# Attention: in two of five ring slots ScalarE writes the rounded exponentials and GpSimd subtracts; value passes that need only the rounded part go first

## The chip, the cores and the metric

The program runs on one core of one Trainium2 chip. Its engines are TensorE (PE in the profile; PEld are its weight loads), VectorE (DVE), ScalarE (ACT), GpSimd (POOL) and SyncE (SP, which only issues DMAs here). The metric is the device time of one execution in microseconds, as the median of several; less is better.

## The reference

A one-block language model: a token mixer (four layers of convolution and a decaying scan), attention with a low-rank key/value projection, and an expert layer. Only the attention is touched. For each of 16 heads and 2 sequences of 2048 tokens:

```python
att = jnp.einsum('bqhd,bkhd->bhqk', q, k) * scale     # scale = 64 ** -0.5
att = jnp.where(causal, att, -jnp.inf)
att = jax.nn.softmax(att, axis=-1)
y = jnp.einsum('bhqk,bkhd->bqhd', att, v)
```

All of it is float32. The kernel keeps that precision on the faster matmul type fp32r, whose operands are rounded: a number x is written as hi + lo, with hi the rounded x and lo = x - hi, and a product is three passes, hi·hi, hi·lo and lo·hi.

## The kernel before

The program is a row of stages: token mixer, latent projection, attention (1016 to 3103 us of the profiled span), router, choice, experts. The attention does 32 jobs, one per head and sequence, which the code counts as `hh` 0 to 3 in eight rounds of a loop. A job has 40 steps (`NS`), one for each block of 512 queries and each 128 keys that causality lets in; the last four steps of a query block lie on the diagonal and are 512, 384, 256 and 128 columns wide.

One step of exponentials passes four engines. TensorE's `scores` puts a 128x512 tile in one of two PSUM banks (`ps_s`, `S_RING` = 2). ACT writes `e` = exp(scale·scores) to one of five ring slots (L1167, `E_RING` = 5). POOL rounds it, `e_hi` (L1079). The remainder `e_lo` = `e` - `e_hi` is taken by DVE in slots 0 to 3 (L1244) and by POOL in slot 4 (L1068). TensorE's `values` then makes three passes (L1279 v_hi·e_hi, L1280 v_hi·e_lo, L1281 v_lo·e_hi) after one wait on the remainder.

Each engine has its own queue, written out by hand, and works it strictly in order. In step s all engines handle these parts: scores and exp for step s+4 (`LAG` = 4), rounding for s+4, the remainder for s+3, values for s. Between them `weave` puts the preparation of the next job. TensorE computes the row maxima tiles `ps_max` (L1341, ring of three), and DVE reduces them (L1225), about one per step; ACT, DVE and POOL split the next q and k into hi and lo (`split`: ACT L1152 to L1154, DVE L1210 and L1213, POOL L1091), four times a job; every fourth maximum group is negated (L1237) and turned by TensorE (L1355). In jobs with odd `hh` the early steps also hold the q and k projections (L1308, L1311) that ACT drains, in even ones the v projection. The split of even jobs is in steps 0, 2, 4 and 6, that of odd jobs in steps 2, 5, 8 and 11.

TensorE writes scores to a bank again two steps later and waits for `e_ready` of the step before that; ACT writes a ring slot after the remainder of its last use is done; POOL writes `e_hi` after `pv_done` of its last use.

## Time and profile before

| | |
|---|---|
| median of 3 runs | 3640.78 us (3639.35 to 3646.89) |
| profiled execution, span | 3635.0 us, so 5.8 us less than the median |
| attention in it | 1016 to 3103 us, 2087 us, 1280 steps, 1.63 us a step |
| PE busy, whole span | 3213.2 us (88%) |
| DVE busy | 2857.0 us (79%) |
| ACT busy | 1659.6 us (46%) |
| POOL busy | 1880.8 us (52%) |
| granted clock of TensorE, mean | 0.951 |

The span runs from the first to the last instruction of one execution; the device time of a run holds a few microseconds around it. Busy shares are averages over stages with different limits. A matmul's end is modelled, so idle time of PE rows is the least that was lost; the rows of PEld, the weight loads ahead of the matmuls, show the same waits from the other side and a little longer. In the granted clock 1.00 is 2.4 GHz and 0.50 is 1.2 GHz. "Idle before, releaser" says what ended a wait. Each line number is one operation of the code printed above.

### The profile page before, as it was taken

Reading aid. Unit: us, or ns where it says so; the run is one execution under the profiler, and the core shown is the slowest. Engines: PE = TensorE matmul, PEld = TensorE weight load, DVE = VectorE, ACT = ScalarE, POOL = GpSimd, SP = SyncE. Lnnn points to the kernel's source line nnn. Section 1 sums busy time; section 2 is a strip of 40 time slices with the busy share of each in tenths; the row PEclk is TensorE's granted clock in tenths of the full one; section 3 lists DMA queues with packets and bytes.
Section 4 is the critical chain, followed back from the end, with each engine's and each line's share of the span. In section 5 each row is a group of like instructions: output and inputs, shape, how many; then the busy total and the mean of one; then the engine's idle time right before and its main releaser. Section 6 shows DMA issues by size and latency. Waiting matters only on the chain. (4 is left out here: it accounts for less than half of the span.)

```text
span 3635.0 us, 60300 instructions
## 1 busy us (share of the span) xinstructions
PE 3213.2 (88%) x15538; PEld 2267.8 (62%) x15538; DVE 2857.0 (79%) x5139; ACT 1659.6 (46%) x3015; POOL 1880.8 (52%) x2359
## 2 busy tenths in 40 slices
PE   6898999999589999999999999999999999785487
PEld 4666766666366666666666666666666666464376
DVE  6988888988588778878878778788778888565754
ACT  4444444444245545555555555545555555100054
POOL 3546455544345656656656566556566667201044
PEclk9999999999899999999999999999999999897589
DMA  3000000000100000000000000000000000441044
GB/s 119 21 7 24 1 25 6 12 1 1 62 6 13 10 10 12 9 12 11 9 12 12 9 11 11 11 9 11 11 11 11 10 8 12 148 152 41 8 136 99
DMA packets 66735, 100.28 MB, mean 28 GB/s; under 512 B 12112, under 2 KB 44112, under 8 KB 66128
## 3 DMA queue, kind: packets, MB, share of 16 engines
q1 hardware_dynamic: 48208, 74.11, 6.7%
q0 software_dynamic: 7680, 12.59, 1.7%
q10 hardware_dynamic: 10496, 9.51, 0.8%
q8 instruction: 146, 2.39, 0.3%
q14 instruction: 205, 1.68, 0.2%
HBM read 62.37 MB, written 33.82 MB: 26 GB/s over the span
## 5 line engine op out<-in xcount | busy, mean ns | idle before, releaser
L1079 POOL TENSOR_SCALAR at_e_hi<-at_e 128x512 fp32r<-128x512 f32 (+3 forms) x1280 | 827.7, 652 | 713.7 <-ACT at_e L1167 560.4
L1167 ACT ACTIVATE at_e<-at_ps_s 128x512 f32<-128x512 f32 (+3 forms) x1280 | 672.8, 530 | 639.3 <-PE at_ps_s L1266 325.1
L1225 DVE TENSOR_REDUCE at_part_max<-at_ps_max 128x1 f32<-128x512 f32 (+3 forms) x1280 | 754.1, 602 | 156.6 <-PE at_ps_max L1344 83.5
L1244 DVE TENSOR_TENSOR at_e_lo<-at_e,at_e_hi 128x512 fp32r<-128x512 f32 (+3 forms) x1024 | 719.0, 709 | 47.5 <-POOL at_e_hi L1079 42.5
L1341 PE MATMUL at_ps_max<-at_k_hh,at_q_hl 128*128 128x512 f32 (+3 forms) x1280 | 536.7, 434 | 70.7 <-DVE at_part_max L1225 48.6
L1279 PE MATMUL at_ps_o<-at_e_hi,at_v_hi 128*66 128x512 f32 (+3 forms) x1280 | 497.8, 389 | 11.8 <-DVE at_e_lo L1244 10.2
L1264 PE MATMUL at_ps_s<-at_q_hl,at_k_hh 128*128 128x512 f32 (+3 forms) x1280 | 481.3, 376 | 27.6 <-issue 22.1
L1266 PE MATMUL at_ps_s<-at_q_hm,at_k_lo 128*128 128x512 f32 (+3 forms) x1280 | 474.6, 371 | 0.0
L1281 PE MATMUL at_ps_o<-at_e_hi,at_v_lo 128*66 128x512 f32 (+3 forms) x1280 | 468.0, 366 | 0.0
L1280 PE MATMUL at_ps_o<-at_e_lo,at_v_hi 128*66 128x512 f32 (+3 forms) x1280 | 466.9, 365 | 0.0
L1068 POOL TENSOR_TENSOR at_e_lo<-at_e,at_e_hi 128x512 fp32r<-128x512 f32 (+2 forms) x256 | 335.3, 1310 | 47.2 <-POOL at_e_hi L1079 38.0
L428 DVE SCALAR_TENSOR_TENSOR tm_u<-tm_xin,tm_conv_w,tm_u 128x512 f32<-128x512 f32 x384 | 318.3, 849 | 44.8 <-ACT tm_xin L329 35.6
L1341 PEld LDWEIGHTS at_ps_max<-at_k_hh,at_q_hl 128*128 128x128 f32 x1280 | 250.4, 197 | 163.5 <-DVE at_part_max L1225 75.2
L1264 PEld LDWEIGHTS at_ps_s<-at_q_hl,at_k_hh 128*128 128x128 f32 x1280 | 246.8, 193 | 133.0 <-issue 26.0
L1266 PEld LDWEIGHTS at_ps_s<-at_q_hm,at_k_lo 128*128 128x128 f32 x1280 | 246.6, 193 | 39.5
L577 PE MATMUL tm_ring_a<-tm_x_hi,tm_w_in_hi 128*128 128x512 f32 x512 | 220.9, 431 | 45.5 <-DVE tm_x_lo L490 26.0
L609 PE MATMUL tm_ring_d<-tm_w_out,tm_u 128*128 128x256 f32 x1024 | 232.4, 384 | 7.8 <-POOL tm_u L307 7.6
L1281 PEld LDWEIGHTS at_ps_o<-at_e_hi,at_v_lo 128*66 128x66 f32 x1280 | 177.8, 139 | 91.9 <-issue 2.6
L1280 PEld LDWEIGHTS at_ps_o<-at_e_lo,at_v_hi 128*66 128x66 f32 x1280 | 179.7, 140 | 72.8 <-issue 10.5
L609 PEld LDWEIGHTS tm_ring_d<-tm_w_out,tm_u 128*128 128x128 f32 x1024 | 195.3, 192 | 40.6 <-POOL tm_u L307 9.8
L1279 PEld LDWEIGHTS at_ps_o<-at_e_hi,at_v_hi 128*66 128x66 f32 x1280 | 184.7, 144 | 52.4 <-DVE at_e_lo L1244 25.8
L282 POOL TENSOR_TENSOR tm_rstd<-tm_var_eps,tm_minus_half 128x4 f32<-128x4 f32 x32 | 33.6, 1050 | 336.7 <-DVE tm_var_eps L467 336.6
(262 smaller groups left out, 5856.8 us busy)
## 6 DMA issues: line engine op xcount, KB each, us to landing
attention_t<-at_o_sb SPq DMA_DIRECT2D x128, 128.0 KB
ro_o_slab<-attention_t SPq DMA_DIRECT2D x8, 2048.0 KB, 11.1
ex_w_up<-in_w_up SPq DMA_DIRECT2D x8, 768.0 KB, 4.1
ex_w_dn<-in_w_dn SPq DMA_DIRECT2D x8, 768.0 KB, 6.0
tm_done<-in_w_in SPq DMA_DIRECT2D x8, 512.0 KB, 5.1
h_mixed<-tm_done SPq DMA_DIRECT2D x8, 512.0 KB, 2.8
la_rows<-h_mixed SPq DMA_DIRECT2D x8, 512.0 KB, 4.5
ro_rows<-h_mixed SPq DMA_DIRECT2D x8, 512.0 KB, 5.3
```

The lines of the kernel that those rows point to most:

```text
L609: mm = pe.matmul(ring_d[n % D_RING][:, j, :], y[:, c, t * P:(t + 1) * P], w_out[:, l, c, :], start=(c == 0), stop=(c == IC - 1))
L1068: pool.tensor_tensor(e_lo[sn % E_RING][:, off:], e[sn % E_RING][:, off:], e_hi[sn % E_RING][:, off:].bitcast(F32), ALU.subtract).then_inc( ...
L1079: pool.tensor_scalar(e_hi[sn % E_RING][:, off:], e[sn % E_RING][:, off:], 1.0, 1.0, ALU.mult, ALU.mult).then_inc(e_rounded.sem, 1)
L1167: act.activation(e[sn % E_RING][:, off:], ps_s[sn % S_RING][:, off:], ACT.Exp, scale=SCALE).then_inc(e_ready.sem, 1)
L1225: dve.tensor_reduce(part_max[:, i, u:u + 1], ps_max[n % MAX_RING][:, 0:w], AX.X, ALU.max).then_inc(max_read.sem, 1)
L1244: dve.tensor_tensor(e_lo[sn % E_RING][:, off:], e[sn % E_RING][:, off:], e_hi[sn % E_RING][:, off:].bitcast(F32), ALU.subtract).then_inc(e ...
L1264: pe.matmul(out[:, off:], k_hh[h][:, keys], q_hl[h][:, queries], start=True, stop=False)
L1266: mm = pe.matmul(out[:, off:], k_lo[h][:, keys], q_hm[h][:, queries], start=False, stop=not diagonal)
L1279: pe.matmul(out[:, off:], v_hi[b][:, kc, h, :], e_hi[i][:, off:], start=(kc == 0), stop=False)
L1280: pe.matmul(out[:, off:], v_hi[b][:, kc, h, :], e_lo[i][:, off:], start=False, stop=False)
L1281: pe.matmul(out[:, off:], v_lo[b][:, kc, h, :], e_hi[i][:, off:], start=False, stop=(s in ENDS)).then_inc(pv_done.sem, 1)
L1341: mm = pe.matmul(out[:, 0:w], q_hl[hn][:, i * P:(i + 1) * P], k_hh[hn][:, u * QB:u * QB + w], start=True, stop=not diagonal)
```

## The change

`ACT_ROUNDS` = (1, 3) and `POOL_SPLITS` = (1, 3). In ring slots 1 and 3 ACT runs the exponential a second time from the same PSUM bank and writes it as fp32r, that is `e_hi`; POOL then computes `e_lo`. In slots 0, 2 and 4 POOL rounds as before and DVE subtracts. `values` waits first for `e_hi` alone, runs v_lo·e_hi and v_hi·e_hi, then waits for `e_lo` and runs v_hi·e_lo. In slots 1 and 3 the PSUM bank is free for the next scores only after the second exponential (`scores_free`).

```diff
+    ACT_ROUNDS, POOL_SPLITS = (1, 3), (1, 3)
...
+        def rounded(g, s):
+            if s % E_RING in ACT_ROUNDS:
+                return e_rounded_act.sem, e_rounded_act.done(g, so_far(s, ACT_ROUNDS))
+            return e_rounded_pool.sem, e_rounded_pool.done(g, s + 1 - so_far(s, ACT_ROUNDS))
+        def scores_free(g, s):
+            if s % E_RING in ACT_ROUNDS:
+                return rounded(g, s)
+            return e_ready.sem, e_ready.done(g, s + 1)
...
 # GpSimd
-                    if (more if on else runs) and sn % E_RING == E_RING - 1:
+                    if (more if on else runs) and sn % E_RING in POOL_SPLITS:
...
-                        pool.wait_ge(e_rounded.sem, e_rounded.done(g + on, sn + 1))
+                        pool.wait_ge(e_ready.sem, e_ready.done(g + on, sn + 1))
+                        pool.wait_ge(pv_done.sem, pv_done.done(g + on, sn + 1 - E_RING))
+                        pool.wait_ge(*rounded(g + on, sn))
...
-                    if (more if on else runs):
+                    if (more if on else runs) and sn % E_RING not in ACT_ROUNDS:
...
 # ScalarE
                         act.activation(e[sn % E_RING][:, off:], ps_s[sn % S_RING][:, off:], ACT.Exp,
                                        scale=SCALE).then_inc(e_ready.sem, 1)
+                        if sn % E_RING in ACT_ROUNDS:
+                            act.wait_ge(pv_done.sem, pv_done.done(g + on, sn + 1 - E_RING))
+                            act.activation(e_hi[sn % E_RING][:, off:], ps_s[sn % S_RING][:, off:], ACT.Exp,
+                                           scale=SCALE).then_inc(e_rounded_act.sem, 1)
...
 # VectorE
-                    if (more if on else runs) and sn % E_RING < E_RING - 1:
+                    if (more if on else runs) and sn % E_RING not in POOL_SPLITS:
...
 # TensorE
-                pe.wait_ge(e_ready.sem, e_ready.done(g, s + 1 - S_RING))
+                pe.wait_ge(*scores_free(g, s - S_RING))
...
+                pe.wait_ge(*rounded(g, s))
+                pe.matmul(out[:, off:], v_lo[b][:, kc, h, :], e_hi[i][:, off:], start=(kc == 0), stop=False)
+                pe.matmul(out[:, off:], v_hi[b][:, kc, h, :], e_hi[i][:, off:], start=False, stop=False)
                 pe.wait_ge(*split_done(g, s))
-                pe.matmul(out[:, off:], v_hi[b][:, kc, h, :], e_hi[i][:, off:], start=(kc == 0), stop=False)
-                pe.matmul(out[:, off:], v_hi[b][:, kc, h, :], e_lo[i][:, off:], start=False, stop=False)
-                pe.matmul(out[:, off:], v_lo[b][:, kc, h, :], e_hi[i][:, off:], start=False,
+                pe.matmul(out[:, off:], v_hi[b][:, kc, h, :], e_lo[i][:, off:], start=False,
                           stop=(s in ENDS)).then_inc(pv_done.sem, 1)
```

The change shifts line numbers by 20 to 26. The first place is ScalarE's queue in a job with `hh` = 0, steps 4 and 5: the third split of q and k (L1152 to L1154), then the exponentials of steps 8 (slot 3) and 9 (slot 4). Before:

```order
L1151 REGISTER_ALU [waits at_pv_done]
L1152 ACTIVATE at_q_hl<-at_q_raw 64x512 [waits at_proj_drained]
L1153 ACTIVATE at_k_hh<-at_k_raw 64x512
L1154 ACTIVATE at_k_hh<-at_k_raw 64x512
L1164 REGISTER_ALU
L1166 REGISTER_ALU [waits at_s_full]
L1167 ACTIVATE at_e<-at_ps_s 128x512 [waits at_e_split_dve]
L1164 REGISTER_ALU
L1166 REGISTER_ALU [waits at_s_full]
L1167 ACTIVATE at_e<-at_ps_s 128x384 [waits at_e_split_pool]
```

After:

```order
L1172 REGISTER_ALU [waits at_pv_done]
L1173 ACTIVATE at_q_hl<-at_q_raw 64x512 [waits at_proj_drained]
L1174 ACTIVATE at_k_hh<-at_k_raw 64x512
L1175 ACTIVATE at_k_hh<-at_k_raw 64x512
L1185 REGISTER_ALU
L1187 REGISTER_ALU [waits at_s_full]
L1188 ACTIVATE at_e<-at_ps_s 128x512 [waits at_e_split_pool]
L1192 ACTIVATE at_e_hi<-at_ps_s 128x512 [waits at_pv_done]
L1185 REGISTER_ALU
L1187 REGISTER_ALU [waits at_s_full]
L1188 ACTIVATE at_e<-at_ps_s 128x384 [waits at_e_split_dve]
```

A second exponential, into `at_e_hi`, now stands between the exponentials of steps 8 and 9; the next split of q and k comes one instruction later.

The second place is VectorE's queue in the same job, steps 4 to 6: the maxima reductions (`at_part_max`), the remainders `at_e_lo` of steps 7 and 8 in the old order, and the fourth split (`at_q_hl`, `at_k_lo`). Before:

```order
L1224 REGISTER_ALU
L1225 TENSOR_REDUCE at_part_max<-at_ps_max 128x1 [waits at_max_full]
L1243 REGISTER_ALU
L1244 TENSOR_TENSOR at_e_lo<-at_e,at_e_hi 128x512 [waits at_e_rounded]
L1224 REGISTER_ALU
L1225 TENSOR_REDUCE at_part_max<-at_ps_max 128x1 [waits at_max_full]
L1243 REGISTER_ALU
L1244 TENSOR_TENSOR at_e_lo<-at_e,at_e_hi 128x512 [waits at_e_rounded]
L1209 REGISTER_ALU [waits at_pv_done]
L1210 TENSOR_TENSOR at_q_hl<-at_q_raw,at_q_hl 64x512 [waits at_q_hi]
L1213 TENSOR_TENSOR at_k_lo<-at_k_raw,at_k_hh 64x512 [waits at_k_hi]
```

After:

```order
L1250 TENSOR_REDUCE at_part_max<-at_ps_max 128x1 [waits at_max_full]
L1268 REGISTER_ALU
L1269 TENSOR_TENSOR at_e_lo<-at_e,at_e_hi 128x512 [waits at_e_rounded_pool]
L1249 REGISTER_ALU
L1250 TENSOR_REDUCE at_part_max<-at_ps_max 128x1 [waits at_max_full]
L1234 REGISTER_ALU [waits at_pv_done]
L1235 TENSOR_TENSOR at_q_hl<-at_q_raw,at_q_hl 64x512 [waits at_q_hi]
L1238 TENSOR_TENSOR at_k_lo<-at_k_raw,at_k_hh 64x512 [waits at_k_hi]
L1249 REGISTER_ALU
L1250 TENSOR_REDUCE at_part_max<-at_ps_max 128x1 [waits at_max_full]
L1268 REGISTER_ALU
L1269 TENSOR_TENSOR at_e_lo<-at_e,at_e_hi 128x384 [waits at_e_rounded_pool]
```

The remainder of step 8 is gone from between the two maxima and the split, and that of step 9 (384 columns, slot 4), which GpSimd took before, stands behind them.

## Rows read from the trace of the kernel before

**Rows 1.** Busy us of each engine in four stretches (A:B length), granted clock, DMA
```profile
core 0: us, PE busy (x) PEld busy (x) DVE busy (x) ACT busy (x) POOL busy (x), PEclk, DMA share, GB/s
1016.00:3103.00 2087.00, 1966.72 (x10005) 1327.99 (x10004) 1692.45 (x2963) 1100.50 (x2086) 1290.37 (x1720) 0.98 0.04 10
1950.97:1971.50 20.53, 16.40 (x80) 10.94 (x79) 17.52 (x32) 13.86 (x27) 13.20 (x18) 0.92 0.10 24
1955.50:1959.50 4.00, 4.00 (x18) 2.88 (x16) 2.74 (x5) 2.56 (x6) 3.35 (x5) 0.57 0.05 12
1998.00:2008.00 10.00, 10.00 (x48) 6.79 (x46) 9.04 (x15) 4.19 (x7) 7.66 (x10) 1.00 0.01 2
```

**Rows 2.** Waits of TensorE's matmuls in 1016 to 3103: us, times, longest
```profile
PE at_ps_max L1341 <- DVE at_part_max L1225: 46.7, 70, 1.6
...
PE at_ps_m L1355 <- DVE at_minus_max L1237: 13.0, 16, 0.9
...
PE at_ps_o L1279 <- DVE at_e_lo L1244: 10.2, 21, 1.1
```

**Rows 3.** Waits of its weight loads, same stretch
```profile
PEld at_ps_max L1341 <- DVE at_part_max L1225: 70.5, 91, 1.7
...
PEld at_ps_o L1279 <- DVE at_e_lo L1244: 25.8, 62, 1.5
...
PEld at_ps_s L1264 <- ACT at_e L1167: 19.4, 30, 0.7
...
PEld at_ps_m L1355 <- DVE at_minus_max L1237: 17.4, 14, 1.3
```

**Rows 4.** Groups by shape, same stretch: busy us, mean ns, idle before
```profile
L1079 POOL TENSOR_SCALAR at_e_hi<-at_e 128x512 fp32r<-128x512 f32 x896 | 638.4, 719 | 517.1 <-ACT at_e L1167 398.2 <-PE at_ps_o L1281 103.5 <-POOL at_q_hm L1091 8.4
...
L1244 DVE TENSOR_TENSOR at_e_lo<-at_e,at_e_hi 128x512 fp32r<-128x512 f32 x704 | 572.6, 815 | 38.6 <-POOL at_e_hi L1079 36.5
...
L1167 ACT ACTIVATE at_e<-at_ps_s 128x512 f32<-128x512 f32 x896 | 529.7, 594 | 442.2 <-PE at_ps_s L1266 325.1 <-PE at_ps_s L1268 84.0 <-DVE at_e_lo L1244 30.3
...
L1068 POOL TENSOR_TENSOR at_e_lo<-at_e,at_e_hi 128x512 fp32r<-128x512 f32 x192 | 283.0, 1474 | 34.0 <-POOL at_e_hi L1079 29.2 <-POOL at_q_hm L1091 4.5 <-PE at_ps_o L1281 0.2
...
L1213 DVE TENSOR_TENSOR at_k_lo<-at_k_raw,at_k_hh 64x512 fp32r<-64x512 f32 x124 | 114.4, 923 | 3.9
...
L1210 DVE TENSOR_TENSOR at_q_hl<-at_q_raw,at_q_hl 64x512 fp32r<-64x512 f32 x124 | 109.2, 881 | 115.4 <-ACT at_q_hl L1152 112.8
```

**Rows 5.** Timeline of TensorE, 1954 to 1966: start, us, instruction, [idle before]
```profile
1954.70 0.32 PE L1341 MATMUL at_ps_max<-at_k_hh,at_q_hl 128*128 128x128 f32 x1 [1.88 <-DVE at_k_lo L1213]
...
1965.00 0.38 PE L1341 MATMUL at_ps_max<-at_k_hh,at_q_hl 128*128 128x256 f32 x1 [0.80 <-DVE at_part_max L1225]
...
1965.72 0.44 PE L1279 MATMUL at_ps_o<-at_e_hi,at_v_hi 128*66 128x512 f32 x1 [0.27 <-DVE at_e_lo L1244]
```

**Rows 6.** Timeline of ScalarE (ACT) from 1950.9
```profile
1951.59 0.28 ACT L1167 ACTIVATE at_e<-at_ps_s 128x128 f32<-128x128 f32 x1
...
1961.78 0.95 ACT L1167 ACTIVATE at_e<-at_ps_s 128x512 f32<-128x512 f32 x2
...
1962.75 0.63 ACT L1152 ACTIVATE at_q_hl<-at_q_raw 64x512 fp32r<-64x512 f32 x1
```

**Rows 7.** Timeline of ScalarE from 1890.5
```profile
1891.08 0.59 ACT L1167 ACTIVATE at_e<-at_ps_s 128x512 f32<-128x512 f32 x1
1891.69 0.63 ACT L1152 ACTIVATE at_q_hl<-at_q_raw 64x512 fp32r<-64x512 f32 x1
```

**Rows 8.** Timeline of VectorE (DVE) from 1950.5
```profile
1961.38 1.11 DVE L1244 TENSOR_TENSOR at_e_lo<-at_e,at_e_hi 128x512 fp32r<-128x512 f32 x1
...
1964.98 0.69 DVE L1244 TENSOR_TENSOR at_e_lo<-at_e,at_e_hi 128x512 fp32r<-128x512 f32 x1
...
1965.79 0.79 DVE L1244 TENSOR_TENSOR at_e_lo<-at_e,at_e_hi 128x512 fp32r<-128x512 f32 x1
...
1966.61 1.39 DVE L1210 TENSOR_TENSOR at_q_hl<-at_q_raw,at_q_hl 64x512 fp32r<-64x512 f32 x1
```

**Rows 9.** Timeline of GpSimd (POOL) from 1956
```profile
1966.22 1.23 POOL L1068 TENSOR_TENSOR at_e_lo<-at_e,at_e_hi 128x384 fp32r<-128x384 f32 x1 [0.18 <-POOL at_e_hi L1079]
```

More of the change, by code:

```diff
@@ L847, in build_attention @@
     S_RING, E_RING, O_RING, MAX_RING = 2, 5, 2, 3
+    ACT_ROUNDS, POOL_SPLITS = (1, 3), (1, 3)
+    TURNS = NS // E_RING
     assert NS % E_RING == 0 and NS % S_RING == 0 and NQB % O_RING == 0 and LAG < E_RING
@@ L921, in build_attention @@
         e_ready = steps("at_e_ready", NS)
-        e_rounded = steps("at_e_rounded", NS)
+        e_rounded_act = steps("at_e_rounded_act", TURNS * len(ACT_ROUNDS))
+        e_rounded_pool = steps("at_e_rounded_pool", TURNS * (E_RING - len(ACT_ROUNDS)))
         rounding_begun = sem("at_rounding_begun")
-        e_split_dve = steps("at_e_split_dve", NS - NS // E_RING)
-        e_split_pool = steps("at_e_split_pool", NS // E_RING)
+        e_split_dve = steps("at_e_split_dve", TURNS * (E_RING - len(POOL_SPLITS)))
+        e_split_pool = steps("at_e_split_pool", TURNS * len(POOL_SPLITS))
         pv_done = steps("at_pv_done", NS, 600)
@@ L933, in build_attention, with so_far @@
         block = ctx.enter_context(nc.Block())
+        def so_far(s, slots):
+            return s // E_RING * len(slots) + sum(1 for x in slots if x <= s % E_RING)
         def split_done(g, s):
-            turn, slot = divmod(s, E_RING)
-            if slot == E_RING - 1:
-                return e_split_pool.sem, e_split_pool.done(g, turn + 1)
-            return e_split_dve.sem, e_split_dve.done(g, (E_RING - 1) * turn + slot + 1)
+            if s % E_RING in POOL_SPLITS:
+                return e_split_pool.sem, e_split_pool.done(g, so_far(s, POOL_SPLITS))
+            return e_split_dve.sem, e_split_dve.done(g, s + 1 - so_far(s, POOL_SPLITS))
+        def rounded(g, s):
[6 more added lines that the diff above has]
+            return e_ready.sem, e_ready.done(g, s + 1)
         def projects_values(hh, rnd, runs):
@@ L1037, in _ @@
         def _(pool):
-            start(pool, [q_hi2, e_rounded, e_split_pool, v_rounded])
+            start(pool, [q_hi2, e_rounded_pool, e_split_pool, v_rounded])
             pool.memset(ident_f[:], 0.0).then_inc(zeroed, 1)
@@ L1085, in job @@
                             on, sn = ahead(s, LAG)
-                            pool.wait_ge(e_rounded.sem, e_rounded.done(g + on, sn + 1))
+                            pool.wait_ge(e_rounded_pool.sem,
+                                         e_rounded_pool.done(g + on, sn + 1 - so_far(sn, ACT_ROUNDS)))
                             on, sn = ahead(s, LAG - 1)
-                            pool.wait_ge(e_split_pool.sem, e_split_pool.done(g + on, (sn + 1) // E_RING))
+                            pool.wait_ge(e_split_pool.sem, e_split_pool.done(g + on, so_far(sn, POOL_SPLITS)))
                             pool.wait_ge(q_hi.sem, q_hi.done(g + 1, c + 1))
@@ L1106, in _ @@
         def _(act):
-            start(act, [proj_drained, v_drained, turned_drained, q_hi, k_hi, k_dup, e_ready, o_copied])
+            start(act, [proj_drained, v_drained, turned_drained, q_hi, k_hi, k_dup, e_ready, e_rounded_act, o_copied])
             act.wait_ge(masks_set, 5)
```

4 lines of the change are left out of this document (2 added, 2 removed).

## The prediction

> **What bounds the kernel now.** I read the stretches first, then the waits of TensorE, then one job in order of time. The attention is 2087 us of the 3635 us span; nothing else is touched. TensorE is busy 1966.72 us of it and DVE 1692.45, ACT and POOL far less [rows 1]. The averages hide two regimes. In 1998 to 2008, the last part of a job, TensorE is busy 10.00 of 10.00 us at clock 1.00; DVE has 9.04, POOL 7.66, ACT 4.19 [rows 1]. There no change on another engine can save anything, and the pass count of TensorE stays as it is. In 1950.97 to 1971.5, the first eleven steps of an even job, TensorE is busy only 16.40 of 20.53 us while DVE has 17.52 and ACT 13.86 [rows 1]. So the time to be won lies in stalls of TensorE early in a job, and the question is which of its waits end on DVE and which on ACT.
>
> The waits answer: TensorE's matmuls wait on DVE's maxima 46.7 us, on the negated maxima 13.0 and on the remainders 10.2 [rows 2], together 69.9. Seen from the weight loads the same three are 70.5, 17.4 and 25.8 [rows 3], together 113.7. I take the middle, 92 us, as what DVE's lateness costs; the two views are its bounds. ACT's exponentials cost the weight loads 19.4 us [rows 3].
>
> One even job shows the mechanism. The maximum at 1965.00 stands idle 0.80 us for DVE, and the value pass at 1965.72 another 0.27 [rows 5]. DVE was late because it had the remainder of step 6 (1.11 us) at 1961.38, that of step 7 at 1964.98 and that of step 8 (0.79 us) at 1965.79 between the maxima [rows 8].
>
> **The change part by part.**
>
> *DVE* loses the remainders of slots 1 and 3 and gets that of slot 4: from 1024 to 768. Of the 704 of full width that took 572.6 us [rows 4] a quarter is 143 us, in a stretch where it is busy 1692.45. In the job above it loses just the two of steps 6 and 8, 1.11 + 0.79 = 1.90 us, and gains the 384-column one of step 9. The stalls of 0.80 and 0.27 us should go.
>
> *POOL* per five full steps: before 5 x 0.719 + 1.474 = 5.07 us, now 3 x 0.719 + 2 x 1.474 = 5.11 us [rows 4], while five average steps (2087 us / 1280 = 1.63 each) last 8.15. No change of load. But a subtraction (1.474) now stands ahead of the rounding of slots 2 and 4 (before: of slot 0), and it starts only after ACT's second exponential. Behind it wait POOL's own roundings and, through them, DVE's remainder of slots 2 and 4 and whatever maximum is queued behind that. The remainder is needed three steps after it is queued, 3 x 1.63 = 4.9 us, so I cost this at nothing; if the cover fails, a blocked DVE costs TensorE up to 1.474 - 0.719 = 0.75 us where it happens.
>
> *Contention between DVE and POOL.* DVE's remainders last 0.69 us when undisturbed and 815 ns on average; q and k remainders 881 and 923 ns [rows 4, 8]. The excess is 704 x 0.125 + 124 x 0.19 + 124 x 0.23 = 140 us. The worst pair is DVE's 1.39 us beside POOL's 1.23 us subtraction [rows 8, 9]. If all of that excess came from the 256 subtractions of POOL, doubling them would add 140 us and eat the 143; if all came from its roundings, removing 512 of 1280 would save 56. I take the middle of -56 and +140, about 40 lost: DVE gains some 100 us of time, not 143. The Trainium skill (SBUF — State Buffer, "SBUF: two separate sides") says that the port pair which DVE shares with GpSimd is locked for a whole instruction when DVE reads two SBUF operands, and the loser waits fully. The pair 1.39 beside 1.23 agrees with waiting in one go, since the operation takes 0.69 without it. Pushed to its end that rule is the third rival below.
>
> *ACT* gets 512 more exponentials of 594 ns at full width [rows 4]: per five steps 7 x 0.594 = 4.16 us instead of 2.97 of 8.15. As a whole that fits; it hurts where ACT has no gap. Three such places can be read.
> (a) Even jobs, step 5: the weight load at 1962.41 waited for the exponential already; ACT ran the exponentials of steps 8 and 9 back to back at 1961.78 and then the next split at 1962.75 without a gap [rows 6]. Slot 3's second exponential lands on TensorE's release of the bank: 16 x 0.594 = 9.5 us.
> (b) Odd jobs, step 2: the exponential of step 6 (slot 1) at 1891.08 is followed at once by the first split at 1891.69 [rows 7], which DVE and then TensorE's first maximum wait for: 16 x 0.594 = 9.5 us.
> (c) Even jobs, step 0: before the first split ACT has the exponential of step 3, 128 columns, 0.28 us [rows 6]; the second of it delays the split, and TensorE stands 1.88 us for that chain at 1954.70 [rows 5]. 16 x 0.28 = 4.5 us.
> I allow one more such place in every second job, where a narrow diagonal step leaves ACT less time before the bank is wanted: 9.5 us. Sum 33 us. The bounds are 0 (all is hidden in later stalls that vanish anyway) and four full second exponentials in the early steps of every job, 32 x 4 x 0.594 = 76 us.
>
> *Value passes.* Two passes now need only `e_hi`; a late remainder has two passes (about 0.4 us) more. This is part of the 10.2 to 25.8 us above and helps to hold POOL's slower remainders. The additional wait on TensorE's queue is one that is nearly always met; it costs nothing. The second exponential's wait for `pv_done` is met by the time the scores are there, since TensorE runs the value passes of step s-1 before the scores of step s+4.
>
> **The sum.** Relief: of 92 us I count 80%, 74 us, because DVE keeps its other work and some stalls come again one step later (bounds: 30% of 69.9 = 21, all of 113.7). Cost on ACT: 33 us (0 to 76). 74 - 33 = 41 us less: span 3635.0 - 41 = 3594, and with the 5.8 us around it 3600. The ends are 3640.8 - 113.7 = 3527 and 3640.8 - 21 + 76 = 3696, neither likely. The clock is left out of the sum: in 1955.5 to 1959.5, right after TensorE's idle 1.88 us, it is granted 0.57, near 1.2 GHz [rows 1, 5]. Since the change leaves that stall, it should leave the dip.
>
> **The rivals.**
> 1. *More than expected.* All DVE stalls go, and ACT's additions fall into time that TensorE no longer needs: 3640.8 - 92 + 9.5 = 3558. For it: DVE loses exactly the instructions between late maxima. Against: (a) and (b) are chains without a gap.
> 2. *Stalls only move.* TensorE is full in the late steps, and the early stalls pass from DVE to the chain ACT, DVE, TensorE of the splits (DVE waited 112.8 us for ACT's q [rows 4]). Relief 40, cost 36: 3637, no change. Against: the stall at 1965.00 hangs on DVE's own queue.
> 3. *POOL and DVE in each other's way.* Each of the 256 added subtractions holds up a two-operand operation of DVE as the worst pair did, 1.39 - 0.69 = 0.70 us: 179 us against the 143 saved. DVE gains nothing, the stalls stay, and ACT's 33 us are added: 3674. This decides once a subtraction costs DVE over 0.56 us on average. Against: the whole excess now is 140 us over 256 subtractions, 0.55 each even if roundings cause none. The port lock of the Trainium skill's page SBUF — State Buffer, told above, would bring this about.
> 4. *ACT becomes the bound of the early steps*: the slower side. All four second exponentials of the first steps, in every job, land on TensorE (76 us), and of the relief only half the smaller view, 35 us, comes: 3682. It decides where the gaps of ACT are under 0.6 us a step. Against: over all its steps ACT is busy 1100.50 of 2087 us [rows 1], and before full-width exponentials it waited 442.2 us, mostly for TensorE [rows 4].
>
> **How the numbers follow.** Forecast (3575 to 3625) 0.56; rival 1 0.18; rival 2 0.12; rival 3 0.05; rival 4 0.09. The likeliest gives 3600. For 8 in 10 the range goes from rival 1, a little lower since both its terms have ends beyond, to somewhat above no change: 3545 to 3648. A measurement of this kernel can tell about 0.2%, 7 us, from no change. Forecast and rival 1 are faster, 0.74, and of rival 2 a sixth, 0.76; same 0.09; slower 0.15.
>
> **What would show it.** DVE's busy time in the attention down by about 100 us (143 less contention), ACT's up by some 270, POOL's about level, all with TensorE's passes unchanged. TensorE's waits on DVE (maxima, negated maxima, remainders) under a third of 69.9 and 113.7. The mean of DVE's full-width remainder between 0.75 and 0.95 us; above 1.1 speaks for rival 3. A new wait of the scores on ACT of some 25 to 35 us beside the 19.4; above 80 speaks for rival 4. The late steps stay at 10.00 busy in 10.00 us. The prediction is wrong if the attention still takes over 2080 us, or if DVE's waits for POOL's rounding grow well past the 36.5 us [rows 4].

## The result: faster by half a per cent, a little under half of what was forecast

| | before | changed |
|---|---|---|
| median of 4 runs each | 3643.84 us (3639.35 to 3647.16) | 3624.66 us (3620.34 to 3629.56) |
| ratio to before | 1 | 0.9951 [0.9939, 0.9964] |
| span of the profiled execution | 3635.0 us | 3624.6 us |
| PE, DVE, ACT, POOL busy, us | 3213.2, 2857.0, 1659.6, 1880.8 | 3212.7, 2759.3, 1851.2, 1812.1 |

The change gives 19 us; 41 were forecast. The time lies in the range (3545 to 3648), on the right side of no change, and at the very edge of the likeliest case's own 3575 to 3625. The two profiled spans differ by 10.4 us only. From the first score matmul to the last value pass the two executions take 2081.1 and 2063.7 us, 17.4 less, and the rest of the program, which the change does not touch, took 1553.9 in the one and 1560.9 in the other. The verdict goes by the medians, and what is compared below is averaged over the jobs of one execution each.

The busy times of DVE (98 us less) and ACT (192 more) moved as announced in direction; POOL, announced as about level, has 69 less. These are the stretches of the changed kernel that answer to [rows 1]: nearly the whole attention, the first eleven steps of the same even job, and ten microseconds late in it.

```profile
core 0: us, PE busy (x) PEld busy (x) DVE busy (x) ACT busy (x) POOL busy (x), PEclk, DMA share, GB/s
1012.00:3092.00 2080.00, 1961.49 (x10048) 1318.61 (x10048) 1606.24 (x2725) 1295.82 (x2604) 1226.33 (x1467) 0.99 0.04 11
1947.37:1965.95 18.58, 15.28 (x80) 9.79 (x79) 15.78 (x28) 15.41 (x32) 11.93 (x15) 1.00 0.10 26
1994.00:2004.00 10.00, 10.00 (x50) 6.75 (x49) 7.46 (x13) 5.86 (x12) 7.45 (x8) 1.00 0.01 2
```

The early stretch is 18.58 us long instead of 20.53; the late one is full as before. So relief came. The waits show what else did. After a line of DVE's own, those of the matmuls (PE) and the weight loads (PEld), with us, times and longest:

```profile
DVE at_e_lo L1269 <- POOL at_e_hi L1099: 94.5, 66, 4.4
...
PEld at_ps_max L1367 <- DVE at_part_max L1250: 45.0, 88, 2.0
...
PEld at_ps_m L1381 <- DVE at_minus_max L1262: 36.8, 42, 1.3
PEld at_ps_s L1289 <- ACT at_e_hi L1192: 35.8, 84, 1.2
PE at_ps_m L1381 <- DVE at_minus_max L1262: 31.4, 48, 1.0
...
PE at_ps_max L1367 <- DVE at_part_max L1250: 17.9, 35, 1.6
...
PEld at_ps_s L1289 <- ACT at_e L1188: 11.2, 17, 0.7
PEld at_ps_o L1307 <- DVE at_e_lo L1269: 11.2, 23, 0.6
```

Beside [rows 2, 3]: the waits for maxima fell from 46.7 to 17.9 us (matmuls) and from 70.5 to 45.0 (weight loads), those for remainders from 25.8 to 11.2. The waits for the **negated maxima rose**, from 13.0 to 31.4 and from 17.4 to 36.8, and 16 waits became 48. Nothing in the change touches that operation. Its group in the changed kernel, by shape, with those of the exponentials, the remainders and POOL's work (busy us, mean ns, idle before):

```profile
L1188 ACT ACTIVATE at_e<-at_ps_s 128x512 f32<-128x512 f32 x896 | 531.7, 594 | 325.2 <-PE at_ps_s L1291 225.3 <-PE at_ps_s L1293 97.0
L1269 DVE TENSOR_TENSOR at_e_lo<-at_e,at_e_hi 128x512 fp32r<-128x512 f32 x576 | 489.2, 850 | 97.5 <-POOL at_e_hi L1099 92.0 <-issue 3.4
L1088 POOL TENSOR_TENSOR at_e_lo<-at_e,at_e_hi 128x512 fp32r<-128x512 f32 x320 | 446.2, 1394 | 266.4 <-ACT at_e_hi L1192 224.9 <-PE at_ps_o L1307 25.4 <-POOL at_q_hm L1112 12.6
L1099 POOL TENSOR_SCALAR at_e_hi<-at_e 128x512 fp32r<-128x512 f32 x576 | 398.9, 695 | 357.4 <-ACT at_e L1188 256.9 <-PE at_ps_o L1307 92.9 <-POOL at_q_hm L1112 4.9
...
L1192 ACT ACTIVATE at_e_hi<-at_ps_s 128x512 fp32r<-128x512 f32 x320 | 189.0, 591 | 0.0
...
L1262 DVE TENSOR_SCALAR at_minus_max<-at_row_max 128x4 fp32r<-128x4 f32 x252 | 84.1, 379 | 6.9
...
L1256 DVE TENSOR_REDUCE at_row_max<-at_part_max 128x4 f32<-128x16 f32 x126 | 21.4, 170 | 4.3
```

And the negation and the reduction ahead of it in the kernel before:

```profile
L1237 DVE TENSOR_SCALAR at_minus_max<-at_row_max 128x4 fp32r<-128x4 f32 x252 | 44.6, 224 | 6.9
...
L1231 DVE TENSOR_REDUCE at_row_max<-at_part_max 128x4 f32<-128x16 f32 x126 | 21.4, 170 | 4.3
```

The negation (L1262, before L1237), 128x4 elements, two to a block of maxima, went from 224 to 379 ns on average, while the reduction `at_row_max` right ahead of it, hardly larger, kept its 170 ns. The median negation takes 0.17 us in either kernel.

One place shows why. It is the last step but one of a job, the same in both kernels. In the changed kernel, first the timeline of DVE (start, us, instruction, idle before):

```profile
1945.70 0.17 DVE L1256 TENSOR_REDUCE at_row_max<-at_part_max 128x4 f32<-128x16 f32 x1
1945.90 0.93 DVE L1262 TENSOR_SCALAR at_minus_max<-at_row_max 128x4 fp32r<-128x4 f32 x2
```

POOL's timeline in the same stretch:

```profile
1945.74 0.99 POOL L1088 TENSOR_TENSOR at_e_lo<-at_e,at_e_hi 128x384 fp32r<-128x384 f32 x1 [0.89 <-ACT at_e_hi L1192]
```

And TensorE's, the turn of the negated maxima and the next job's first scores:

```profile
1946.89 0.46 PE L1381 MATMUL at_ps_m<-at_ident_r,at_minus_max 128*66 128x128 f32 x4 [0.53 <-DVE at_minus_max L1262]
...
1947.37 0.46 PE L1289 MATMUL at_ps_s<-at_q_hl,at_k_hh 128*128 128x512 f32 x1
```

The same place in the kernel before, DVE:

```profile
1949.98 0.17 DVE L1231 TENSOR_REDUCE at_row_max<-at_part_max 128x4 f32<-128x16 f32 x1
1950.18 0.24 DVE L1237 TENSOR_SCALAR at_minus_max<-at_row_max 128x4 fp32r<-128x4 f32 x2
```

POOL there:

```profile
1949.73 0.51 POOL L1079 TENSOR_SCALAR at_e_hi<-at_e 128x384 fp32r<-128x384 f32 x1 [0.69 <-ACT at_e L1167]
1950.81 0.48 POOL L1079 TENSOR_SCALAR at_e_hi<-at_e 128x256 fp32r<-128x256 f32 x1 [0.57 <-ACT at_e L1167]
```

And TensorE's turn, with no idle time before it:

```profile
1950.48 0.46 PE L1355 MATMUL at_ps_m<-at_ident_r,at_minus_max 128*66 128x128 f32 x4
```

Before, the two negations take 0.24 us together, as one rounding of POOL ends (1950.24) and well before the next (1950.81). Changed, they take 0.93, and they end (1946.83) just when POOL's new subtraction of slot 1, from 1945.74 for 0.99 us, is over (1946.73). TensorE then stands 0.53 us before the turn of the negated maxima, and the scores behind it, the first of the next job (1947.37), are late too.

To see this in every job I measured steps: the time from one step's first score matmul to the next step's, averaged over the even and over the odd jobs of the trace. Left out are the last job, which prepares no other, and of step 39 the six at the end of a round of four jobs in which TensorE waits several us more for nothing that the profile shows (4.55 us on average before, 5.31 in the changed kernel, so those six are 0.76 longer). The steps that moved by over 0.15 us, in us:

| step | before | changed | turn first | negate | ACT only | what stands there |
|---|---|---|---|---|---|---|
| even 7 | 3.34 | 2.18 | 2.16 | 1.79 | 2.31 | maxima, remainders, and the clock |
| even 8 | 1.85 | 1.43 | 1.49 | 1.43 | 1.43 | TensorE's clock, see below |
| even 9 | 2.16 | 1.69 | 1.67 | 2.06 | 2.46 | maxima, remainders |
| even 23 | 1.90 | 1.09 | 1.09 | 1.09 | 1.52 | the same |
| even 2, 6 together | 3.15 | 2.69 | 2.74 | 2.69 | 2.80 | step 2 the clock, step 6 maxima |
| odd 17, 18 together | 4.16 | 3.18 | 3.17 | 3.22 | 3.55 | the same |
| even 0 | 1.40 | 1.67 | 1.56 | 1.61 | 1.52 | the clock |
| even 5 | 1.61 | 2.04 | 2.02 | 2.04 | 2.10 | scores wait for the bank |
| odd 3 | 3.08 | 3.25 | 3.25 | 3.26 | 3.36 | ACT ahead of the first split |
| odd 23 | 0.94 | 1.32 | 1.32 | 1.32 | 1.32 | narrow step, bank |
| **even 39** | 0.76 | 1.46 | 0.76 | 0.68 | 0.76 | negation, turn |
| **odd 39** | 0.74 | 1.43 | 0.73 | 0.68 | 0.74 | negation, turn |
| even 14 | 1.38 | 1.75 | 1.70 | 1.53 | 1.38 | negation, turn |
| odd 6 | 3.00 | 3.31 | 3.32 | 3.31 | 3.00 | q remainder beside POOL |
| all 40, even | 64.58 | 62.96 | 62.33 | 61.59 | 63.13 | |
| all 40, odd | 65.25 | 65.79 | 65.09 | 64.94 | 65.14 | |

(The last three columns are kernels of the next section.) Times 16 jobs of each kind, with the small gains of even 1 and odd 16: the gains are 4.5 x 16 = 72 us, ACT's three places (even 5, odd 3, odd 23) cost 0.98 x 16 = 16, even 0 costs 0.27 x 16 = 4, and the last four, which no term of the sum held, 2.07 x 16 = 33. Together 19 us less.

A part of the 72 us is not shorter stalls but TensorE's clock. In the attention of the kernel before, 21 stretches, 85 us in all, are at 0.50 (1.2 GHz); in the changed kernel 10, of 48 us. Half of TensorE's busy time in them is the most that they can have cost: 41.0 us before, 20.5 changed. Seven of the 16 even jobs have such a stretch in steps 7 to 9 before, none in the changed kernel; one of them, before (step 7 to 2628.66, then step 8):

```profile
2624.00:2628.00 4.00, 1.51 (x9) 1.04 (x8) 3.91 (x6) 1.65 (x5) 3.13 (x5) 1.00 0.00 0
2628.00:2632.00 4.00, 4.00 (x12) 2.68 (x11) 3.88 (x7) 0.60 (x1) 1.63 (x4) 0.57 0.00 0
```

The same steps of that job in the changed kernel:

```profile
2616.00:2620.00 4.00, 3.06 (x15) 1.89 (x14) 3.88 (x6) 1.91 (x6) 2.84 (x5) 1.00 0.00 0
2620.00:2624.00 4.00, 3.69 (x21) 2.45 (x19) 3.94 (x8) 2.04 (x5) 2.17 (x3) 1.00 0.00 0
```

In step 7 TensorE waits 1.54 and 0.95 us for DVE before, and then runs at half clock; changed, it waits 0.94 us and stays at full clock. Taking only those jobs in which a step is at full clock throughout, even 8 takes 1.38 us before (9 jobs) and 1.43 changed (16), even 2 takes 1.07 in both (4 and 10), even 0 takes 1.23 and 1.22 (11 and 9), and even 7 takes 2.51 and 2.18 (9 and 16). So even 8 and even 2 are the clock alone, and even 0 is no cost of ACT. For steps 7 to 9 together the bound is 16 us before and nothing changed: up to 16 of the 72 us. For the other three kernels of the table the bound over the whole attention is 23.5, 18.4 and 21.2 us, beside the 20.5 of the changed one, so what sets them apart from it is hardly the clock.

### The profile page after: what moved, and what is told of

It is laid out like the page before. It is cut to its first block and busy times, and to the rows that moved or that the text cites. A ratio compares the mean times of both kernels' runs of the same rounds, so it can differ in the third digit from the quotient of the medians.

```text
span 3624.6 us, 60480 instructions
## 1 busy us (share of the span) xinstructions
PE 3212.7 (89%) x15538; PEld 2263.5 (62%) x15538; DVE 2759.3 (76%) x4883; ACT 1851.2 (51%) x3527; POOL 1812.1 (50%) x2103
## 5 line engine op out<-in xcount | busy, mean ns | idle before, releaser
L1088 POOL TENSOR_TENSOR at_e_lo<-at_e,at_e_hi 128x512 fp32r<-128x512 f32 (+3 forms) x512 | 597.3, 1167 | 435.1 <-ACT at_e_hi L1192 367.1
L1099 POOL TENSOR_SCALAR at_e_hi<-at_e 128x512 fp32r<-128x512 f32 (+3 forms) x768 | 507.5, 663 | 380.7 <-ACT at_e L1188 273.1
L1269 DVE TENSOR_TENSOR at_e_lo<-at_e,at_e_hi 128x512 fp32r<-128x512 f32 (+3 forms) x768 | 574.8, 752 | 100.6 <-POOL at_e_hi L1099 94.5
L1367 PE MATMUL at_ps_max<-at_k_hh,at_q_hl 128*128 128x512 f32 (+3 forms) x1280 | 526.7, 427 | 42.4 <-DVE at_part_max L1250 19.2
L1304 PE MATMUL at_ps_o<-at_e_hi,at_v_lo 128*66 128x512 f32 (+3 forms) x1280 | 492.2, 385 | 0.0
L1305 PE MATMUL at_ps_o<-at_e_hi,at_v_hi 128*66 128x512 f32 (+3 forms) x1280 | 463.4, 362 | 0.0
L1289 PEld LDWEIGHTS at_ps_s<-at_q_hl,at_k_hh 128*128 128x128 f32 x1280 | 243.9, 191 | 155.8 <-ACT at_e_hi L1192 35.8
L1192 ACT ACTIVATE at_e_hi<-at_ps_s 128x512 fp32r<-128x512 f32 (+3 forms) x512 | 258.4, 505 | 0.0
L1307 PEld LDWEIGHTS at_ps_o<-at_e_lo,at_v_hi 128*66 128x66 f32 x1280 | 176.3, 138 | 100.9 <-DVE at_e_lo L1269 11.2
L579 PE MATMUL tm_ring_a<-tm_x_hi,tm_w_in_lo 128*128 128x512 f32 x512 | 206.2, 403 | 0.0
```

The costliest lines, as they stand in the source:

```text
L1088: pool.tensor_tensor(e_lo[sn % E_RING][:, off:], e[sn % E_RING][:, off:], e_hi[sn % E_RING][:, off:].bitcast(F32), ALU.subtract).then_inc( ...
L1099: pool.tensor_scalar(e_hi[sn % E_RING][:, off:], e[sn % E_RING][:, off:], 1.0, 1.0, ALU.mult, ALU.mult).then_inc(e_rounded_pool.sem, 1)
L1269: dve.tensor_tensor(e_lo[sn % E_RING][:, off:], e[sn % E_RING][:, off:], e_hi[sn % E_RING][:, off:].bitcast(F32), ALU.subtract).then_inc(e ...
L1289: pe.matmul(out[:, off:], k_hh[h][:, keys], q_hl[h][:, queries], start=True, stop=False)
L1304: pe.matmul(out[:, off:], v_lo[b][:, kc, h, :], e_hi[i][:, off:], start=(kc == 0), stop=False)
L1305: pe.matmul(out[:, off:], v_hi[b][:, kc, h, :], e_hi[i][:, off:], start=False, stop=False)
```

## The experiments

Two theories stood at the start. **Theory A**: relief and ACT's cost were sized about right, and the missing 22 us (41 - 19) are DVE's small negation, held up by POOL's subtraction. **Rival B**: the relief never came in full, or stalls were only handed on. All kernels are edits of the changed kernel, but for e4 and e7, which are edits of the kernel before. A difference between two edits is one of their medians; each ratio is to the kernel before in the same batch.

### The collision itself

**e1_turn_first.** POOL's subtraction that falls into the last step but one waits until the negations are done. It adds a wait and takes no work away.

```diff
                         pool.wait_ge(*rounded(g + on, sn))
+                        if s == NS - 2:
+                            pool.wait_ge(max_step.sem, max_step.done(g + 1, 3 * NQB))
```

> The kernel after, but in step 38 of each job GpSimd's subtraction of slot 1 also waits until VectorE has negated the last maxima (max_step). Nothing else moves. Theory A, a collision: in the profile after, that subtraction runs 0.99 us just when VectorE starts the first 128x4 negation, which then takes 0.86 us instead of 0.17, and step 39 is 0.7 us longer in each job. With the subtraction behind it, the negations take 0.17 again and step 39 falls back from 1.43 to 0.75 us: 31 x 0.69 = 21 us less than the kernel after, near 3604. Rival B, the second exponential is what made the last steps longer: ScalarE's copies of the turned row come after it; then this wait changes nothing (3625) or costs the 0.5 us by which GpSimd starts later.

Measured: 3601.05 us, ratio 0.9885 [0.9870, 0.9900], 24 us less than the changed kernel. The same place in the same job of this kernel, DVE's timeline:

```profile
1933.96 0.24 DVE L1264 TENSOR_SCALAR at_minus_max<-at_row_max 128x4 fp32r<-128x4 f32 x2
```

And POOL's, now after it:

```profile
1934.39 1.28 POOL L1090 TENSOR_TENSOR at_e_lo<-at_e,at_e_hi 128x384 fp32r<-128x384 f32 x1 [1.47 <-ACT at_e L1190]
```

The two negations are back to 0.24 us, and step 39 to 0.76 and 0.73. Making POOL *later* made the kernel faster, by as much as the forecast had missed: this kernel stands within 1.1 us of the predicted 3600. That nearness is partly luck, since other terms of the sum were off and cancel, as is told below.

**e2_negate.** The negation leaves the form that is held up: two reductions of the partial maxima with `negate`, straight to `minus_max`, in place of a reduction and two multiplications by -1. POOL stays as in the changed kernel.

```diff
-                            dve.tensor_reduce(row_max[:, ts], part_max[:, ts, :], AX.X,
-                                              ALU.max).then_inc(max_step.sem, 1)
-                            dve.wait_ge(max_step.sem, max_step.done(g + 1, 3 * c + 1))
...
-                                dve.tensor_scalar(minus_max[:, ts, col], row_max[:, ts], -1.0, None,
-                                                  ALU.mult).then_inc(max_step.sem, 1)
+                                dve.tensor_reduce(minus_max[:, ts, col], part_max[:, ts, :], AX.X, ALU.max,
+                                                  negate=True).then_inc(max_step.sem, 1)
```

> The kernel after, but VectorE makes the negated maxima by two TENSOR_REDUCE that negate (128x16 to 128x4) in place of one reduce and two TENSOR_SCALAR of 128x4. Theory A (only operations like the TENSOR_SCALAR and the two-operand ones are held up beside GpSimd's subtraction, reductions are not): no reduction takes over 0.2 us, VectorE's time for the negated maxima falls from 96 + 21 us to about 43 us, and the stalls at step 39 (0.69 us, every job), step 14 of even jobs (0.37) go: 21 + 6 = 27 us less than the kernel after, near 3598, and a few more for the operation saved. Rival B (any operation of VectorE waits there, or the second exponential is to blame): the reductions take the same 0.86 us and the time stays within 5 us of the kernel after, but for some 0.2 us at steps where the chain is waited for.

Measured: 3583.38 us, ratio 0.9835 [0.9822, 0.9849], 41 us less than the changed kernel. The negations' group in this kernel, by shape:

```profile
L1258 DVE TENSOR_REDUCE at_minus_max<-at_part_max 128x4 fp32r<-128x16 f32 x252 | 31.2, 166 | 7.0
```

None of the 256 lasted over 174 ns, though POOL's subtractions are where they were: 142 of them ended while an instruction of POOL that had begun before them went on. Of the negations of the changed kernel none did. TensorE's wait for the negated maxima is 7.4 us (31.4 in the changed kernel).

**e7_before_negate.** The same edit on the kernel *before*, to separate what it is worth by itself.

> The kernel before with the negated maxima made by reductions that negate, as in the run on the kernel after. Theory A (the collision belongs to the change: before, only 15 us of the negations' 57 us were delay, and TensorE waited 13.0 to 17.4 us for them): 5 to 15 us less than before, 3627 to 3637, against 41 us on the kernel after; the difference of 26 to 36 us is what the change lost there. Rival B (one operation less in the chain is worth the 41 us in either kernel): about 3600.

Measured: 3626.93 us, ratio 0.9948 [0.9934, 0.9961], 18 us less than before, a little over what Theory A allowed. One instruction and one wait of DVE less in each block of maxima, at places where TensorE waits. So of e2's 41 us some 18 are its own and 41 - 18 = 23 are the collision, near what e1 measured another way (24). The split depends on the kernel that it is taken from: where ACT rounds and POOL subtracts in slot 4 alone (e6 and e9 below) the same edit is worth only 9 us, which leaves 32 for the collision. By the table the steps that wait for negations, both 39 and even 14, lost 28 us. The three agree on 23 to 32, not closer. (The clock blurs them: its bound in the attention is 36.2 us in e7 against 41.0 before, and 14.7 in e9 against 21.2 in e6, so some 5 of the 18 and most of the 9 us may be its work.)

### Which part of the change brought the relief

**e4_order_only.** The order of the value passes and their two waits, put into the kernel before.

```diff
+                pe.wait_ge(e_rounded.sem, e_rounded.done(g, s + 1))
+                pe.matmul(out[:, off:], v_lo[b][:, kc, h, :], e_hi[i][:, off:], start=(kc == 0), stop=False)
+                pe.matmul(out[:, off:], v_hi[b][:, kc, h, :], e_hi[i][:, off:], start=False, stop=False)
                 pe.wait_ge(*split_done(g, s))
-                pe.matmul(out[:, off:], v_hi[b][:, kc, h, :], e_hi[i][:, off:], start=(kc == 0), stop=False)
```

> The kernel before with one part of the change alone: the value passes v_lo x e_hi and v_hi x e_hi go first after a wait on the rounding, v_hi x e_lo last after the wait on the remainder. Theory A: this part takes only waits of the value passes on VectorE's remainder, 10.2 us by the matmuls and 25.8 by the weight loads; part of it is handed on to the next wait. 5 to 20 us less than before: 3624 to 3639. Rival B: since VectorE is no earlier, the stall moves whole to the next maximum: 3644, no change.

Measured: 3638.33 us, ratio 0.9991 [0.9982, 1.0000]: about 3 us, hardly clear of nothing.

**e10_old_values.** The other way round: the changed kernel with the old order and its one wait.

> The changed kernel with the order of the value passes and their one wait put back as in the kernel before (v_hi e_hi, v_hi e_lo, v_lo e_hi after one wait for the remainder). Question: does the order of the value passes matter once POOL, whose subtractions take twice as long, makes the remainders of slots 1 and 3. Theory A (by the run of the order alone on the kernel before, about 3 us): 3625 to 3632 us, and the waits of value passes for e_lo (weight loads 11.2 us in the changed kernel) rise to 15 to 30 us, most of which later waits would have taken anyway. Rival B (the order is needed for the slower remainders): 3638 us or more, and the value passes wait for e_lo by more than 30 us.

Measured: 3627.77 us, ratio 0.9961 [0.9947, 0.9974], against the changed kernel's 0.9951 [0.9939, 0.9964]. The value passes' waits for `e_lo` rose from 11.2 to 18.0 us in the weight loads, and even step 7 by 0.41 us, but even steps 9 and 14 gave 0.38 back, and odd 15 lost 0.24. From both sides the order is worth about 3 us, at the edge of what these runs resolve, with or without POOL's slower remainders.

**e5_pool_only.** POOL subtracts in slots 1 and 3, and also rounds in all five; no second exponential (`ACT_ROUNDS` = (), `POOL_SPLITS` = (1, 3)).

> The kernel after without second exponentials: GpSimd rounds all five slots as before and subtracts in slots 1 and 3; VectorE has the remainders of slots 0, 2 and 4; value passes in the new order. Theory A (ScalarE's second exponential is there to make room on GpSimd, and its price of 20 to 27 us on the scores is less than what the room is worth): GpSimd has 5 x 0.719 + 2 x 1.474 = 6.5 us per five steps that last 6.9 us in the late part of a job, so roundings come late, value passes wait, and the time is above the kernel before, 3650 to 3720. Rival B (GpSimd keeps up): the relief of VectorE stays and the price of the second exponentials is saved: 3600 or less.

Measured: 3671.12 us, ratio 1.0073 [1.0059, 1.0086]: slower than before, as Theory A had it. DVE stands for POOL's rounding, 94.5 us in the changed kernel, here:

```profile
DVE at_e_lo L1268 <- POOL at_e_hi L1098: 179.7, 199, 3.1
```

Steps even 23 and odd 18 gain as in the changed kernel (1.03 and 0.84 us), but even 24 and 25 lose 1.16 and 0.73 and odd 6 and 19 1.53 and 0.77. POOL is busy 1477 of 2080 us, and its mean load hides that it is late in these steps.

**e6_act_only.** ACT rounds slots 1 and 3, the subtractions stay where they were before (`POOL_SPLITS` = (4,)). DVE keeps its 1024 remainders.

> The kernel after, but GpSimd subtracts in slot 4 alone and VectorE in 0 to 3, as in the kernel before; ScalarE writes e_hi in slots 1 and 3. Theory A (the 72 us won in the kernel after come from VectorE's shorter queue): VectorE has as many remainders as before, only disturbed less by GpSimd, so the gain is small and the price on ScalarE of about 20 us stays: 3640 to 3660, with the negations undisturbed (57 us or less in sum) and step 39 at 0.75 us. Rival B (they come from the rounded part being ready earlier and GpSimd's load being lower): 3625 or less.

Measured: 3615.80 us, ratio 0.9920 [0.9907, 0.9934]. I had put 3640 to 3660 beside Theory A, because DVE's queue loses nothing; that was wrong, Rival B was right. Two groups of DVE in this kernel, by shape, say where it comes from:

```profile
L1269 DVE TENSOR_TENSOR at_e_lo<-at_e,at_e_hi 128x512 fp32r<-128x512 f32 x704 | 531.0, 756 | 47.6 <-POOL at_e_hi L1099 45.1
...
L1262 DVE TENSOR_SCALAR at_minus_max<-at_row_max 128x4 fp32r<-128x4 f32 x252 | 43.6, 220 | 6.9
```

The full-width remainder takes 756 ns, against 815 before [rows 4] and 850 in the changed kernel; the negation 220. POOL is busy 980 us instead of 1280. DVE does the same work and does it quicker, since POOL is less in its way, and a remainder in slots 1 and 3 no longer waits for POOL; how much each of the two is worth was not separated. By the table, even steps 7 and 8 gain 1.03 and 0.42 of the 1.16 and 0.42 that the whole change gains there. What the move of the subtractions adds is in even 9 (0.77), even 23 (0.43) and odd 17 and 18 together (0.37); what it costs is in both steps 39, even 14 and odd 6, and comes to more.

**e9_negate_act.** e6 with the negating reductions: is the move worth anything once no negation can be held up?

> As the second exponentials alone (slots 1 and 3 rounded by ACT, POOL still subtracts in slot 4 only and DVE in slots 0 to 3; 3615.8 us), with the negated maxima made by two reductions with negate. Question: what are POOL's subtractions in slots 1 and 3 instead of slot 4 worth once no negation can be held up. Theory A (the move of the subtractions is a gain of its own, hidden in the changed kernel by the held-up negations): this kernel takes 3615.8 - 17 (what negating reductions gave the kernel before) = 3599 us, 3593 to 3607, and stays 10 to 24 us behind the changed kernel with negating reductions (3583.4). Rival B (the move is worth nothing; all that remains once the negations are cured is ACT's rounding): 3583 us, 3578 to 3590, level with it. Reading: steps 9, 18 and 23 are longer here by 0.3 to 0.8 us under A.

Measured: 3607.26 us, ratio 0.9902 [0.9887, 0.9917], 0.3 us past the upper end of Theory A's interval (3593 to 3607); Rival B (3578 to 3590) falls. With e7 this fills a table (medians, us):

| | negation by -1 | reductions with `negate` | gained |
|---|---|---|---|
| kernel before | 3643.8 | 3626.9 | 17 |
| ACT rounds, POOL subtracts slot 4 (e6, e9) | 3615.8 | 3607.3 | 9 |
| changed: POOL subtracts slots 1 and 3 (e2) | 3624.7 | 3583.4 | 41 |

Down the first column the move of POOL's subtractions costs 9 us, down the second it gains 24. It is a real gain that the negation hid. (Here and in the table medians of several batches are compared; within its own batch e7 gained 18 us, and by the ratios the lowest difference, e6 to e9, is 7.)

### ACT's bank

**e3_copy.** ACT makes `e_hi` by a copy of `e` from SBUF, so that the PSUM bank is free after the first exponential, as before the change.

```diff
-            if s % E_RING in ACT_ROUNDS:
-                return rounded(g, s)
             return e_ready.sem, e_ready.done(g, s + 1)
...
-                            act.activation(e_hi[sn % E_RING][:, off:], ps_s[sn % S_RING][:, off:], ACT.Exp,
-                                           scale=SCALE).then_inc(e_rounded_act.sem, 1)
+                            act.wait_ge(e_ready.sem, e_ready.done(g + on, sn + 1))
+                            act.activation(e_hi[sn % E_RING][:, off:], e[sn % E_RING][:, off:],
+                                           ACT.Copy).then_inc(e_rounded_act.sem, 1)
```

> The kernel after, but ScalarE makes e_hi in slots 1 and 3 by a copy of e from SBUF instead of a second exponential from PSUM, so the scores' bank is free after the first. ScalarE's work is the same but for one wait for its own result. Theory A (the price of the second exponential is mostly the bank held longer: scores stall 0.49 + 0.18 + 0.21 us more in steps 5, 3 and 23 of even jobs and 0.38 in step 23 of odd ones): TensorE's waits of the scores on at_e_hi (14.1 and 35.8 us) vanish, 16 x 1.26 = 20 us less than the kernel after, near 3605. Rival B (the price is ScalarE's time, whatever it reads): the waits change their name to at_e and the time stays at 3625 or rises by the added wait.

Measured: 3617.20 us, ratio 0.9933 [0.9919, 0.9946], 7 us less than the changed kernel. Neither theory is met cleanly. The scores' weight loads wait for ACT's first exponential alone:

```profile
PEld at_ps_s L1288 <- ACT at_e L1186: 23.8, 37, 1.0
```

They were 35.8 + 11.2 us, and even step 5 (1.72), even 23 (0.87) and odd 23 (0.94) lose what ACT had cost them. But the copy takes longer than the second exponential did (591 ns):

```profile
L1191 ACT ACTIVATE at_e_hi<-at_e 128x512 fp32r<-128x512 f32 x320 | 202.3, 632 | 29.4
```

This is its group, 632 ns on average, and with the wait ahead of it ACT is later: even 1 and 7 lose 0.35 and 0.32, even 24 0.41, odd 6 0.23. A part of the 7 us is the collision again, as the subtraction shifted: odd step 39 is back at 0.73, even 39 at 1.13.

**e8_negate_copy.** e2 and e3 together, the candidate for the best version.

> The kernel after with both the negating reductions and ScalarE's copy from SBUF in place of the second exponential. Of the copy's 7.5 us on the kernel after, step 39 was shorter by 0.33 us in even and 0.69 us in odd jobs, which is 16 us: its later start only moved GpSimd's subtraction out of the negation's way. Theory A: with the negations safe anyway, the copy's own balance shows: the bank free earlier in steps 3, 5 and 23 (16 x 1.1 = 18 us less) against ScalarE later by its wait (steps 1, 4, 7, 8, 24 of even jobs, 16 x 1.5 = 24 us more): 3583 + 5 to 10, near 3590. Rival B: the copy is worth its 7.5 us by the bank: 3576.

Measured: 3580.02 us, ratio 0.9817 [0.9804, 0.9830] to before, against e2's 0.9835 [0.9822, 0.9849]. The intervals overlap: whether the copy adds anything is open. Both beat the changed kernel, by 1.1 to 1.3%, and the kernel before by 1.6 to 1.8%.

## Why the prediction was right and wrong

- **The bound and the early steps: right for most.** Late steps stayed at 10.00 of 10.00 us, and the gains lie mostly in the early steps named, where maxima and remainders shared DVE's queue; even 23 and odd 17 and 18 (29 us together) lie later in the job and were not named. The stalls of 0.80 and 0.27 us in the job shown are part of the 20.53 to 18.58 us.
- **The relief: 72 us against 74, and the agreement is luck.** The sum held stalls alone, and up to 16 of the 72 are the clock. The prediction gave the relief to DVE's shorter queue ("loses just the two of steps 6 and 8"). e6 has the full queue and still gains 28 us; in it the same steps shrink by 2.5 x 16 = 40 us (the growth of even 9 counted in), of which again up to 16 are the clock, as it has no stretch at 0.50 in steps 7 to 9 either. So over half of what the steps gained (24 of 56 us if the clock's bound is taken off both) needs no shorter queue: ACT's rounding gives it, with 300 us less of load on POOL. The shorter queue without ACT's rounding is e5, where POOL is late, so its worth by itself stays open. 
- **ACT's places: right in kind, the term oversized.** 33 us were set, 16 to 18 measured. (a) even step 5 cost 0.43 instead of 0.594, (b) odd jobs 0.17, in step 3, instead of 0.594; (c) did not come as priced: even 0 at full clock is the same in both kernels, and the wait for the first split, 1.88 us at 1954.70 before, is 2.01 in the same job of the changed kernel, 0.13 more instead of 0.28. The one place allowed in addition is odd step 23 with 0.38, a narrow diagonal step as described. The announced wait of the scores of 25 to 35 us beside the 19.4 came as 35.8 and 11.2, 27.6 more in all. ACT's busy time rose by 192 us, not by 270: the second exponentials add up to 258 us (320 of the 512 are of full width), and they run partly over the first ones.
- **The contention of DVE and POOL: this step failed.** The sum priced it at 40 of 143 us, and DVE's total bears this out (98 us less busy, 143 - 40 = 103). But it charged it only to operations with two operands, where the row showed it (1.39 us beside 1.23), and the 40 us stand in no term of the sum. The full-width remainder came out at 850 ns, in the announced 750 to 950. The negation, which the rows did not show beside a subtraction, was not asked about at all: it was counted among the waits that the change relieves. It stands directly on TensorE's path, so each 0.7 us of delay there went to the end. It is most of the 33 us in the last four lines of the table: steps 39 are 1.39 x 16 = 22 us, even 14 another 6, and e1 gave back 24. With what was measured in place of each term the sum is 72 - 16 - 4 - 33 = 19 us, and 3625 us.
- **Rival 3 had the mechanism and the wrong victim.** It let the subtractions eat DVE's gain; DVE's busy time fell by 98 us all the same, and 256 operations of 0.17 us decided. Rival 2's price (3637) and rival 1 did not come. Rival 4's all-steps case did not either.
- **The announced signs.** "Under a third of 69.9 and 113.7" did not come: with the negation the three waits are still 49 and 93 us. "Over 2080 us" did not come either: the 2087 us before began 6 us ahead of the first score matmul, and counted so the attention now takes 2070. DVE's waits for POOL's rounding grew past 36.5 us, to 92.0, which was named as what would make the prediction wrong; it was a bad sign to choose, since the kernel with the negating reductions has 76.6 of it and is 41 us quicker. Those waits lie where DVE has time. e5 shows what they look like where it has none: 179.7.
- **The clock: wrong to leave out.** The prediction had the stall of 1.88 us unchanged and so the dip behind it. The stall stayed (2.01 us), and the dip of that job is gone: 1.00 throughout 1947.37 to 1965.95. In the attention the stretches at 0.50 fell from 21 to 10, which is worth up to 41.0 - 20.5 = 20.5 us in this pair of traces, the size of the whole net gain. Over the span both traces have 0.951 all the same, since the rest of the program was granted less in the changed kernel's. Fifteen other executions of the kernel before had 0.949 on average, the four of the changed kernel 0.952. What makes the clock fall in one job and not in another is not shown by these runs.
- **POOL's later work "at nothing": nearly.** The cover held for the roundings, but odd step 6 lost 0.31 us (5 us in all): VectorE's q remainder ran 1.48 us beside POOL's subtraction.

## What to carry to other kernels

When work is moved to GpSimd, list what VectorE runs beside it at each place, the tiny operations first: an operation of 170 ns on the path that TensorE waits for became up to 1.27 us here, and a wait that keeps the two apart can be worth more than the move. Written as a reduction, the small operation was not held up here. Before a gain is put down to shorter waits, compare the steps that ran at full clock in both kernels. And a forecast sum that comes out right in one term says nothing of that term's cause until one part of the change has been run alone.
